# Softmax per head on ScalarE, split probabilities on TensorE, second norm on GpSimd

**Profile.** One profiled execution on the slowest core, in us unless ns is written; L12 is line 12 of the kernel. 1 busy time (PEld: TensorE's weight loads), 2 busy tenths in 40 slices (PEclk: granted clock), 3 DMA queues, 4 the chain that ended last, 5 costly groups with the idle time before them and its releaser, 6 DMA issues.

```text
span 269.4 us, 5733 instructions
## 1 busy us (share of the span) xinstructions
PE 254.0 (94%) x1701; PEld 228.9 (85%) x1701; DVE 156.1 (58%) x493; ACT 133.2 (49%) x353; POOL 142.6 (53%) x191
## 2 busy tenths in 40 slices
PE   8799999999999999879999989999999999999990
PEld 7678798997998899659999978888888888899990
DVE  0538469698587598547878433333333333335895
ACT  2564455665465462563333415666666666544220
POOL 8533358889446424577777702555666555550000
PEclk9999999999999999999999999999999999999997
DMA  6999990000000008995365635667654542216954
GB/s 176 374 378 381 336 167 1 1 2 0 0 2 0 0 4 273 324 354 204 103 197 180 205 115 140 196 188 207 201 163 157 162 136 78 96 64 206 387 210 156
DMA packets 30367, 43.93 MB, mean 163 GB/s; under 512 B 7073, under 2 KB 23202, under 8 KB 30082
## 3 DMA queue, kind: packets, MB, share of 16 engines
q1 hardware_dynamic: 24288, 26.33, 32.7%
q0 software_dynamic: 3792, 10.43, 10.5%
q10 hardware_dynamic: 2258, 6.82, 7.6%
HBM read 26.91 MB, written 18.77 MB: 170 GB/s over the span
## 4 chain that ended last, share of the span: by engine, by line
PE 66%; POOL 11%; DMA 8%; DVE 6%; issue 5%; ACT 1%; SPq 1%; DVEq 0%; POOLq 0%
PE quad L790 15%; PE result L595 12%; POOL tokens_by_expert L481 10%; PE quad L574 9%; PE result L802 8%; PE turned L784 4%; DMA tokens_by_expert<-rows,pos 4%; PE quad L731 4%; DMA attn_w<-in_wv 3%; PE turned L586 3%; PE turned L731 2%; PE quad L796 2%; DVE x_all L1403 1%; PE result L559 1%; PE quad L547 1%
## 5 line engine op out<-in xcount | busy, mean ns | idle before, releaser
L522 POOL DMA_INDIRECT results<-expert_bufs,keep x47 | 45.1, 959 | 41.6 <-ACT expert_bufs L1029 41.6
L790 PE MATMUL quad<-we_sb,expert_bufs 128*128 x188 | 48.5, 380 | 0.0
L1378 DVE TENSOR_TENSOR expert_bufs<-expert_bufs,quad 128x128 f32<-128x128 f32 x47 | 13.6, 289 | 48.1 <-ACT expert_bufs L1022 48.1
L595 PE MATMUL result<-vo_sb,pt_sb 128*128 128x256 f32 (+1 forms) x160 | 37.6, 382 | 0.9 <-ACT pt_sb L910 0.8
L481 POOL DMA_INDIRECT tokens_by_expert<-rows,pos x32 | 31.7, 992 | 10.5 <-issue 7.6
L790 PEld LDWEIGHTS quad<-we_sb,expert_bufs 128*128 128x128 f32 x188 | 32.0, 190 | 2.6
L595 PEld LDWEIGHTS result<-vo_sb,pt_sb 128*128 128x128 f32 (+1 forms) x160 | 29.5, 190 | 5.5 <-ACT pt_sb L910 1.3
L731 PE MATMUL quad<-x2t_high,wsi_high 128*128 128x256 f32 x112 | 32.2, 287 | 0.0
L731 PE MATMUL quad<-x2t_high,wsi_low 128*128 128x256 f32 x112 | 31.6, 282 | 0.0
L731 PE MATMUL quad<-low,wsi_high 128*128 128x256 f32 x112 | 31.3, 279 | 0.0
L437 POOL TENSOR_TENSOR xt_low<-rows,xt_high 128x256 fp32r<-128x256 f32 x16 | 11.7, 730 | 31.9 <-ACT xt_high L873 28.1
(11 more groups left out here) (207 smaller groups left out, 603.2 us busy)
## 6 DMA issues: line engine op xcount, KB each, us to landing
we_sb<-in_w_expert ACTq DMA_DIRECT2D x4, 1536.0 KB, 9.1
expert_bufs<-tokens_by_expert SPq DMA_DIRECT2D x47, 130.0 KB, 2.2
tokens_by_expert<-filler SPq DMA_DIRECT2D x1, 3968.0 KB, 22.9
tokens_by_expert<-tokens_by_expert SPq DMA_DIRECT2D x16, 130.0 KB
rows<-in_x_t SPq DMA_DIRECT2D x4, 512.0 KB, 10.2
rows<-results SPq DMA_DIRECT2D x4, 512.0 KB, 7.7
we_sb<-results SPq DMA_DIRECT2D x4, 512.0 KB, 8.5
x_all<-in_x SPq DMA_DIRECT2D x3, 512.0 KB, 10.6
```

Source lines behind the costliest of these rows:

```text
L522: pool.indirect_dma_start(results_dram, bass.IndirectOffsetOnAxis(keep[:, t, 0:1].bitcast(U32), 0), ys[:, t % YS_RING, :], None).then_inc( ...
L595: last = mm(result_x, pt_sb[0:KEYS[c], c, :], vo_sb[0:KEYS[c], t // TB, c, :], start=(c == 0), stop=(c == KC - 1))
L790: last = mm(quad[:, 0, t % 2, 0:2 * P], xst[:, t % 2, k, :], we_flat[:, bass.ds(off + k * 2 * P, 2 * P)], start=(k == 0), stop=(k == KD - 1))
L1378: v.tensor_tensor(eh[:, t % 2, :], esg[:, t % 2, :], quad[:, 0, t % 2, P:2 * P], ALU.mult).then_inc(S["eh_set"], 1)
```

**Old kernel.**

| What | Value |
| --- | --- |
| median of 3 runs | 272.37 us |
| the profiled execution's own time, and its span | 271.46 us, 269.4 us |
| PE, DVE, ACT, POOL busy over the span | 254.0, 156.1, 133.2, 142.6 us |
| busy from 75 to 90 us (15 us): PE, DVE, ACT, POOL | 15.00, 10.29, 8.50, 7.94 us |
| mean granted TensorE clock over the span | 0.995 |
| first turn of probabilities (start of the steps) | 33.77 us |
| two successive turns of probabilities in the middle | start at 77.87 and 82.51 us |
| the exponential of one tile, L885, one instruction of 616 columns | 0.81 us |
| GpSimd per tile: xt_low, probs, rstd | 0.73, 1.22, 0.55 us |

**Reference program.**

```python
# x (2, 1024, 256), ctx (2, 77, 256); 8 heads of 64, 16 experts of 128, top 2
def xattn(x, ctx):                       # x is the normalized input
    q, k, v = heads(x @ Wq), heads(ctx @ Wk), heads(ctx @ Wv)
    attn = softmax(einsum('bhid,bhjd->bhij', q, k) * 64 ** -0.5, axis=-1)
    return einsum('bhij,bhjd->bhid', attn, v).reshape(...) @ Wo + bo
x = x + xattn(layernorm(x), ctx)
h = layernorm(x)
gates = softmax(h @ Wg.T); scores, inds = top_k(gates, 2)   # renormalized
y = sum of the two chosen experts' (silu(h @ gate) * (h @ up)) @ down, weighted
y = y + sigmoid(h @ Wsg.T) * ((silu(h @ Ws_gate.T) * (h @ Ws_up.T)) @ Ws_down.T)
return x + y
```

**Modification.** Five things change together.

- The scores stay in PSUM. VectorE still finds each head's maximum, and then makes eight biases, the negative maximum times the row's scale. ScalarE computes the exponential straight from PSUM in eight instructions of 77 columns, one per head, with a bias and a scale from SBUF, and each accumulates its head's sum. The subtraction over 616 columns and the sum over 616 columns on VectorE are gone. The scores' buffer is free when the exponentials are done, and not when the subtraction is.
- `probs` turned and `vo` are each split into a high and a low fp32r half. The product is three fp32r passes, high x high, high x low and low x high, for each of five key blocks, in place of five fp32 products. VectorE makes the low halves.
- The second norm is applied by GpSimd in one instruction, and ScalarE's activation for it is gone.
- The folding of `vo` uses three PSUM places and not two, and its order on ScalarE and VectorE is other than before.
- The weight split of the shared expert goes by 256 columns and not by 512, so it takes about twice as many steps. On ScalarE it stands ahead of the copy of the turned second norm.

```diff
-        SPLIT = 512
+        SPLIT = 256
...
         def vo_ps(n):
-            return (turned if n % 2 else result)[:, 0, 0:D]
+            return (turned[:, 0, 0:D], turned[:, 1, 0:D], result[:, 0, 0:D])[n % 3]
...
-            def rstd(t):
+            def normalize2(t):
                 pool.wait_ge(S["var2_set"], t + 1)
                 pool.tensor_tensor(rstd2[:, t:t + 1], var2[:, t:t + 1], exponent[:, :], ALU.pow).then_inc(S["rstd2_set"], 1)
                 pool.wait_ge(S["rstd2_set"], t + 1)
-                pool.tensor_tensor(offset2[:, t:t + 1], minus_mean[:, t:t + 1], rstd2[:, t:t + 1],
-                                   ALU.mult).then_inc(S["offset2_set"], 1)
+                pool.tensor_scalar(rows0[:, t, 0:D], x_all[:, t, :], moments2[:, t, 0:1], rstd2[:, t:t + 1],
+                                   ALU.subtract, ALU.mult).then_inc(S["xn2_set"], 1)
...
             def scores(t):
                 pe.wait_ge(S["xt_set"], t + 1)
                 if t >= 2:
-                    pe.wait_ge(S["shifted"], t - 1)
+                    pe.wait_ge(S["exps_set"], t - 1)
...
             def attend(t):
-                pe.wait_ge(S["pt_set"], t + 1)
                 if t >= 1:
                     pe.wait_ge(S["x2_set"], t)
                 for c in range(KC):
-                    last = mm(result_x, pt_sb[0:KEYS[c], c, :], vo_sb[0:KEYS[c], t // TB, c, :],
-                              start=(c == 0), stop=(c == KC - 1))
+                    pe.wait_ge(S["pt_high_set"], 2 * t + 1 + c // (KC - 1))
+                    for vo in (vo_high, vo_low):
+                        mm(result_x, pt_high[0:KEYS[c], c, :], vo[0:KEYS[c], t // TB, c, :],
+                           start=(c == 0 and vo is vo_high), stop=False)
+                pe.wait_ge(S["pt_set"], t + 1)
+                for c in range(KC):
+                    last = mm(result_x, pt_low[0:KEYS[c], c, :], vo_high[0:KEYS[c], t // TB, c, :],
+                              start=False, stop=(c == KC - 1))
                 last.then_inc(S["attn_in_ps"], 1)
...
             def exps(t):
-                act.wait_ge(S["shifted"], t + 1)
+                par = t % 2
+                act.wait_ge(S["bias_set"], t + 1)
                 if t % G4 == 0:
                     act.wait_ge(S["rstd1_set"], t // G4 + 1)
-                nc.scalar.activation(probs[:, t % 2, :], probs[:, t % 2, :], ACT.Exp, scale=rstd1[:, t:t + 1]).then_inc(S["exps_set"], 1)
+                if t >= 2:
+                    act.wait_ge(S["pt_in_ps"], t - 1)
+                    act.wait_ge(S["recip_set"], t - 1)
+                for h in range(H):
+                    c = h % HH * M
+                    last = nc.scalar.activation(probs[:, par, h * M:(h + 1) * M], quad[:, par, h // HH, c:c + M], ACT.Exp,
+                                                bias=sbias[:, par, h:h + 1], scale=rstd1[:, t:t + 1],
+                                                accum_out=ssum[:, par, h:h + 1])
+                last.then_inc(S["exps_set"], 1)
...
+            def vo_rest(n):
+                b, c = n // KC, n % KC
+                dve.wait_ge(S["vo_high_set"], n + 1)
+                v.tensor_tensor(vo_low[0:KEYS[c], b, c, :], vo_ps(n)[0:KEYS[c], :], vo_high[0:KEYS[c], b, c, :].bitcast(F32),
+                                ALU.subtract).then_inc(S["vo_set"], 1)
+            def pt_rest(t):
+                dve.wait_ge(S["pt_high_set"], 2 * t + 1)
+                v.tensor_tensor(pt_low[:, 0:KC - 1, :].rearrange("p c k -> p (c k)"), turned[:, 0, :],
+                                pt_high[:, 0:KC - 1, :].rearrange("p c k -> p (c k)").bitcast(F32), ALU.subtract)
+                dve.wait_ge(S["pt_high_set"], 2 * t + 2)
+                v.tensor_tensor(pt_low[0:KEYS[-1], KC - 1, :], turned[0:KEYS[-1], 1, 0:P],
+                                pt_high[0:KEYS[-1], KC - 1, :].bitcast(F32), ALU.subtract).then_inc(S["pt_set"], 1)
...
-            def shift(t):
+            def head_bias(t):
                 par = t % 2
                 dve.wait_ge(S["max_found"], t + 1)
+                if t % G4 == 0:
+                    dve.wait_ge(S["rstd1_set"], t // G4 + 1)
                 if t >= 2:
-                    dve.wait_ge(S["pt_in_ps"], t - 1)
-                v.tensor_tensor(probs[:, par, :].rearrange("p (a h m) -> p a h m", a=2, h=HH),
-                                quad[:, par, :, 0:HALF].rearrange("p a (h m) -> p a h m", h=HH),
-                                smax[:, par, :].rearrange("p (a h) -> p a h", a=2).unsqueeze(3).to_broadcast([P, 2, HH, M]),
-                                ALU.subtract).then_inc(S["shifted"], 1)
-
-            def sums(t):
+                    dve.wait_ge(S["exps_set"], t - 1)
+                v.tensor_scalar(sbias[:, par, :], smax[:, par, :], rstd1[:, t:t + 1], -1.0, ALU.mult, ALU.mult).then_inc(S["bias_set"], 1)
+
+            def invert(t):
                 par = t % 2
                 dve.wait_ge(S["exps_set"], t + 1)
-                v.tensor_reduce(ssum[:, par, :], probs[:, par, :].rearrange("p (h m) -> p h m", h=H), AX,
-                                ALU.add).then_inc(S["summed"], 1)
```

More of the change, by code:

```diff
@@ L114, in build @@
             g_high = early_sb("g_high", [P, B, KD, HM], F32R)
-            vo_sb = early_sb("vo_sb", [P, B, KC, D])
+            vo_high = early_sb("vo_high", [P, B, KC, D], F32R)
             ws_raw = early_sb("ws_raw", [P, KD * 2 * SHID + SJ * D])
@@ L118, in build @@
             filler = early_sb("filler", [P, D])
+            early_sb("unused_too", [P, E * EW * 3 // 4 - KD * 2 * SHID - SJ * D - B * KD * HM - D])
+            vo_low = early_sb("vo_low", [P, B, KC, D], F32R)
         low = sb("low", [P, KD * T * P + SJ * D], F32R)
@@ L141, in build @@
         rstd2 = sb("rstd2", [P, T])
-        offset2 = sb("offset2", [P, T])
-        minus_mean = sb("minus_mean", [P, T])
         exponent = sb("exponent", [P, 1])
@@ L147, in build @@
         smax = sb("smax", [P, 2, H])
+        sbias = sb("sbias", [P, 2, H])
         ssum = sb("ssum", [P, 2, H])
@@ L150, in build @@
         probs = sb("probs", [P, 2, HM])
-        pt_sb = sb("pt_sb", [P, KC, P])
+        pt_high = sb("pt_high", [P, KC, P], F32R)
+        pt_low = sb("pt_low", [P, KC, P], F32R)
         sg = sb("sg", [P, 2, ST])
@@ L244, in build @@
         names = """kv_w_in wv_in wq_in wo_in bo_in wr_in ws_in we_in rows_filled filler_set blocks_cleared
-            ident_cleared ident_set kt_in_ps kt_set vt_in_ps vt_set g_in_ps g_high_set g_set vo_in_ps vo_set
+            ident_cleared ident_set kt_in_ps kt_set vt_in_ps vt_set g_in_ps g_high_set g_set vo_in_ps vo_high_set vo_set
             dve_link pool_link consts_set
-            var1_set rstd1_set wq_mean_set wq_set xt_high_set xt_set scores_in_ps max_found shifted exps_set summed recip_set probs_set
-            pt_in_ps pt_set attn_in_ps x2_set stats2_set moments2_set var2_set rstd2_set offset2_set
+            var1_set rstd1_set wq_mean_set wq_set xt_high_set xt_set scores_in_ps max_found bias_set exps_set recip_set probs_set
+            pt_in_ps pt_high_set pt_set attn_in_ps x2_set stats2_set moments2_set var2_set rstd2_set
             xn2_set xn2t_in_ps xn2t_set
@@ L495, in step @@
                 if 1 <= t:
-                    rstd(t - 1)
+                    normalize2(t - 1)
                 if t in (1, 5):
@@ L543, in fold_q @@
                 if n > KD:
-                    pe.wait_ge(S["vo_set"], KC)
+                    pe.wait_ge(S["vo_set"], 3)
                 for j in range(PAIRS):
@@ L554, in fold_o @@
                     n = b * KC + c
-                    if n >= 2:
-                        pe.wait_ge(S["vo_set"], n - 1)
+                    if n >= 3:
+                        pe.wait_ge(S["vo_set"], n - 2)
                     pairs = [j for j in range(PAIRS) if j * 2 * M < c * P + KEYS[c] and (j + 1) * 2 * M > c * P]
@@ L691, in step @@
                     pe.wait_ge(S["ws_split"], len(ws_slices))
-                    pe.wait_ge(S["shifted"], T - 1)
+                    pe.wait_ge(S["exps_set"], T - 1)
                     shared_in(0, (0,))
@@ L696, in step @@
                 if t == T - 1:
-                    pe.wait_ge(S["shifted"], T)
+                    pe.wait_ge(S["exps_set"], T)
                     pe.wait_ge(S["x2t_low_set"], T - G4)
@@ L877, in vo_out @@
                 b, c = n // KC, n % KC
-                copy(vo_sb[0:KEYS[c], b, c, :], vo_ps(n)[0:KEYS[c], :]).then_inc(S["vo_set"], 1)
+                copy(vo_high[0:KEYS[c], b, c, :], vo_ps(n)[0:KEYS[c], :]).then_inc(S["vo_high_set"], 1)
             def exps(t):
-                act.wait_ge(S["shifted"], t + 1)
+                par = t % 2
+                act.wait_ge(S["bias_set"], t + 1)
                 if t % G4 == 0:
                     act.wait_ge(S["rstd1_set"], t // G4 + 1)
-                nc.scalar.activation(probs[:, t % 2, :], probs[:, t % 2, :], ACT.Exp, scale=rstd1[:, t:t + 1]).then_inc(S["exps_set"], 1)
+                if t >= 2:
```

(68 more changed lines are left out.)

**Outcome.** Run time went up by 5.2%.

The changed kernel takes 286.36 us (median of 4 runs, 285.98 to 286.49), against 272.37 us: a ratio of 1.0518, with a 95% interval of 1.0472 to 1.0563. It is 14 us slower. The profiled execution has a span of 284.2 us (before: 269.4).

A forecast was written before the change was run, and what follows sets the result against it. ScalarE was to replace TensorE as the limit: 14 tiles at about 5.3 us, 74 us against 69 us, plus about 2 us at the start, less 0.7 us at the end, about +6 us: 278 us, range 269 to 285.

The forecast's parts named there:

- What a head costs: ScalarE's exponential for one head of 77 columns: 0.51 - 0.15 + 0.10 = 0.46 us, eight 3.7 us in place of 0.81 us.
- The 0.6 us for the two other copies of a tile: Part of ScalarE's work per tile, beside the exponentials and the 0.75 us copies of the turned probabilities.
- ScalarE as the limit of every tile: Steps over the tiles: ScalarE needs about 5.1 us, 5.4 while weights are split; 14 tiles at about 5.3 us are 74 us.
- VectorE relieved: In the steps over the 16 tiles, the change was claimed to relieve VectorE; no size given.
- the logits: TensorE's logits, some 4 us of the 69 us of steps before, against 74 us of ScalarE-limited tiles after.
- TensorE's saving: Attention passes per tile, 1.79 us for 2.16 us: 0.37 us less, at most 6 us in all; tile about 4.27 us.
- GpSimd's period in the steps: In the steps, GpSimd with one more operation stays under the period; no cost added.
- the 0.7 us that the last two steps were to give back: End of the steps over the 16 tiles: the last two steps return 0.7 us.
- About 2 us of delay: Ahead of the first step: the two exponentials there delay it by about 2 us.
- The way to the other side: Eight activations overlap, a head costs 0.3 us, TensorE stays the limit, about 267 us; faster by over 2% had chance 0.1.

**Why the prediction was wrong.**

The prediction was 278 us with a range of 269 to 285 us; the direction was right, but the measured 286.4 us lies outside, and the loss is 14 us where 6 us were forecast.

**The main cause of the outcome** is the eight exponentials per tile on ScalarE, which run in turn with VectorE's work and not beside it. With one exponential of 616 columns in their place, and all else of the change kept (the head sums and heads' own maxima left out), the span fell from 284.2 to 274.2 us, by 10.0 of the 14.8 us lost. The order of VectorE's queue is part of it: with the inverse of the sums put behind the next tile's biases and the residual ahead of the low halves, nothing left out, the eight exponentials remained and the span was 276.4 us. With one exponential and the residual ahead of the low halves it was 269.7 us, so the eight still cost 6.7 us after the orders were mended. The second cause is the second norm on GpSimd: with only the last three norms put back on ScalarE the span fell by 3.1 us.

**What a head costs.** The prediction put a head at 0.46 us and eight at 3.7 us, from activations with a pointer bias and scale and an accumulator read. The trace shows 0.39 us and about 3.2 us. This term was too large, not too small, and the loss came out larger all the same. The 0.6 us for the two other copies of a tile stand in none of the rows that the prediction names for them; the trace of the kernel before has 0.39 and 0.37 us for them, from start to end.

**The step that failed: ScalarE as the limit of every tile, by its sum of work, with VectorE relieved.** The prediction added up ScalarE's work (5.3 us a tile), took it as the pace of 14 tiles (74 us), and let the logits and the rest hide behind it; that gave 5 us for the steps. The same 14 tiles took 77.8 us, and all steps 9.5 us more than before. ScalarE was busy 68.24 of 83 us there, about 4.5 us a tile, so it was not the limit by work, and a plain tile, without logits or statistics of later tiles, took 4.8 to 5.0 us, less than forecast. VectorE was not relieved: it was busy 56.81 of 73 us before and 59.00 of 83 us after, as low halves and biases took the place of the subtraction and the sum. Its queue had the inverse, which waits for all exponentials, ahead of the next maximum and biases. This made a ring through two queues, and where VectorE also had the statistics of later tiles, the ring set the pace: four of the 15 intervals from one turn of the probabilities to the next hold 6.6 of the 9.5 us. The logits came on top and did not hide: such a tile took 6.4 us. With the inverse alone put behind the next biases, the four intervals took 20.9 us in place of 27.1, and the steps were 4.3 us shorter. With the residual put ahead of the low halves as well, ScalarE's queue did set the pace of some tiles, but the steps were then only 1.8 us longer than before the change. So the limit that was forecast is there, and is worth less than the 5 us it was given.

**TensorE's saving.** The prediction had the attention's fp32r passes at 1.79 us a tile in place of 2.16 us, and the trace has 1.79 us. It had TensorE's tile at 4.27 us, and with one exponential and the residual ahead of the low halves the tile took 4.25 us. What it did not see is that the change itself hides this saving even without the exponentials: with one exponential alone a tile took 4.75 us, because the low halves delay the residual for which the next attention waits.

**GpSimd.** The prediction looked at GpSimd's period in the steps alone. The second norm there costs 1.23 us and stands among the scatters of the last tiles, which set the start of the experts. The stretch from the last turn of the probabilities to the first expert product grew by 3.9 us, and with the last three norms put back on ScalarE it shrank by 2.8 us. This term was missing from the sum. It makes up the miss together with the steps, which lost 4.5 us more than forecast; the 0.7 us that the last two steps were to give back did not come.

**The start.** About 2 us of delay were forecast ahead of the first step, and 1.5 us were measured; with one exponential they were gone (the first turn at 33.1 us, against 33.8 us before the change). ScalarE copies high halves of `vo` behind the first two tiles' exponentials, and the first turn waited for VectorE's low halves of these.

**The way to the other side.** It was to take cheap exponentials, TensorE as the limit and about 267 us. With a cheap exponential and the residual's order mended as well the kernel took 271.5 us, a ratio of 0.998 to the kernel before with an interval of 0.9955 to 1.0011. The steps gained 3.3 us, and the stretch with the scatters took 4.3 us back.

**What stays open.** The softmax of the kernel before was not put back alone, the finer weight split and the new order of folding were not taken back alone, and the last norms were not moved in a kernel with the other mends, so whether the fp32r passes alone would gain is not shown. Of the 3.9 us behind the steps, about 1 us is not accounted for by the norms of the last three tiles. What GpSimd's norm costs in the steps was not measured.

**What to carry to other kernels.**

Before adding up busy times, write down each engine's queue and follow who waits for whom once around: an instruction that waits for a late result blocks all that stands behind it, and the ring that this closes can set the pace while no engine is full (here VectorE stood 15.5 us at the inverse, and TensorE was idle 11.75 of 83 us). When work is split into small activations, count starts and accumulator reads (0.39 us for 77 columns here, against 0.88 us for 616 columns in one), and put what consumes their result behind what feeds the next ones. When work moves to an engine that is idle on average, look at the stretch where that engine alone sets the pace: GpSimd's norm took 1.04 us more per tile than the offset before it, and taking the last three off GpSimd made the stretch with the scatters 2.8 us shorter.

**What the runs showed of the hardware that was not expected.**

- An instruction of VectorE on 128 x 8 elements took 0.23 us, or 1.24 us where GpSimd had just begun 616 columns with two inputs; both then ended within 0.03 us of each other. Another, on 128 x 4 elements, took 1.00 us (69.03 to 70.03 us) beside 616 columns that GpSimd ended at 70.00 us; in the kernel before it took 0.25 us.
- GpSimd's tensor_scalar with two operands from SBUF took 1.23 us for 128 x 256 fp32, more than its tensor_tensor of the same shape (0.73 us), and twice ScalarE's 0.60 us for the same norm.
